# Edge walks of 416 steps, with the work between their halves spread and the edge-count comparisons in eight parts

### What does this kernel compute?

```python
xn = _layernorm(x)
x = x + gnn0(xn, src, dst) + mix0(xn)      # segment_sum(take(xn @ W, src), dst); attention, MLP of width 768
x = x + ffn0(_layernorm(x))                # 16 experts, 2 per token
xn = _layernorm(x)
x = x + gnn1(xn, src, dst) + mix1(xn)      # three times segment_max(h[src], dst); linear attention
x = x + ffn1(_layernorm(x))                # 8 experts, 2 per token
```

### Which lines change?

A turn is 26 steps with a ring of 13, and a walk has 16 turns: 5, one of its own between the halves, and 10 (without a second half, one at the end). The stores take seven and six slots. The work between the halves moves from `after` and `before` into `between(vec, n)`, called after each step n of the turn of its own. The digits of 104 steps are copied into PSUM as floats, and each comparison covers 26 of them: `is_low` after the steps 10, 13, 16 and 19, `is_high` after the next one. `Mlp0` uses two PSUM banks in place of three for its hidden layer, since bank 4 holds the digits, and its other pieces move to earlier step numbers. The wait for the normalisation's square root moves two or three steps behind its request.

```diff
-RING = 14
+RING = 13
 TURN = 2 * RING
-STORE = RING // 2
-TURNS = SLOTS * G
+PARTS = ((0, 7), (7, 6))
+TURNS = SLOTS * G + 1
 LANE = TURNS * TURN
 HOT = LANE // (G - 1)
+HOT_AT = (10, 13, 16, 19)
+HOT_STEP = HOT // len(HOT_AT)
...
             turn = 0
-            for w in work:
+            for n, w in enumerate(work):
                 w.before(engine, which)
+                if n == 1:
+                    between(turn, w)
+                    turn += 1
...
-                            pool.wait_ge(walked, i * TURN + (h * RING + j + 2 + 1))
+                            pool.wait_ge(walked, i * TURN + (h * RING + min(j + 2, RING) + 1))
...
+        self.digits = c.bank[4][:, 0:2 * HOT].rearrange("p (a n) -> p a n", a=2)
...
         if n == 8:
-            eng.wait_ge(self.counted, g + 1)
-            eng.tensor_tensor(self.is_low[:, :, :],
-                              self.low[:, part].unsqueeze(2).to_broadcast([P, HOT, LO]),
-                              c.count_up[:, 0:LO].unsqueeze(1).to_broadcast([P, HOT, LO]), ALU.is_equal)
-        if n == 18:
-            eng.tensor_tensor(self.is_high[:, :, :],
-                              self.dst[:, part].unsqueeze(2).to_broadcast([P, HOT, HI]),
-                              c.count_up[:, 0:HI].unsqueeze(1).to_broadcast([P, HOT, HI]),
+            eng.tensor_copy(self.digits[:, 0, :], self.low[:, part])
+            eng.tensor_copy(self.digits[:, 1, :], self.dst[:, part]).then_inc(self.digits_in, 1)
+        if n in HOT_AT:
+            k = HOT_AT.index(n)
+            at = slice(k * HOT_STEP, (k + 1) * HOT_STEP)
+            if k == 0:
+                eng.wait_ge(self.digits_in, g + 1)
+                eng.wait_ge(self.counted, g + 1)
+            eng.tensor_tensor(self.is_low[:, at, :],
+                              self.digits[:, 0, at].unsqueeze(2).to_broadcast([P, HOT_STEP, LO]),
+                              self.up[:, :].unsqueeze(1).to_broadcast([P, HOT_STEP, LO]), ALU.is_equal)
+        if n - 1 in HOT_AT:
+            k = HOT_AT.index(n - 1)
+            at = slice(k * HOT_STEP, (k + 1) * HOT_STEP)
+            eng.tensor_tensor(self.is_high[:, at, :],
+                              self.digits[:, 1, at].unsqueeze(2).to_broadcast([P, HOT_STEP, HI]),
+                              self.up[:, 0:HI].unsqueeze(1).to_broadcast([P, HOT_STEP, HI]),
                               ALU.is_equal).then_inc(self.hot, 1)
...
+    def between(self, eng, n):
+        c = self.c
+        heads = [(k, h) for k in range(KD) for h in range(P // HEAD0)]
+        if n == 0:
+            self.chain = Chain(eng, self.step)
+            eng.wait_ge(self.closed, 1)
+            for k, h in heads:
+                part = slice(h * HEAD0, (h + 1) * HEAD0)
+                at = k * P + h * HEAD0
+                last = eng.tensor_reduce(self.top[part, k:k + 1], self.sums[part, at:at + HEAD0], AX.X, ALU.max)
...
+        if n == 3:
+            eng.wait_ge(self.exp_ready, 1)
...
+        if n == 8:
+            eng.wait_ge(self.map_done, 1)
...
+    def between(self, eng, n):
+        self.kv.between(eng, n)
+        if n in (12, 14, 16, 18, 20):
+            last = self.stats(eng, 0, (n - 12) // 2)
...
+        if n == 23:
+            self.norm.scales(eng, Chain(eng, self.norm.step, 4), 0)
+        if n == 24:
             for j in range(J):
                 self.normalised(eng, 0, j)
...
-        if n in (42, 46, 50, 54, 55):
-            j = (42, 46, 50, 54, 55).index(n)
+        if n in (35, 38, 41, 44, 47):
+            j = (n - 35) // 3
...
-                        last = eng.matmul(c.bank[2 + n % 3][:, 0:HALF], self.w1[:, k, f * P:f * P + P],
+                        last = eng.matmul(c.bank[2 + n % 2][:, 0:HALF], self.w1[:, k, f * P:f * P + P],
```

More of the change, by code:

```diff
@@ L56 @@
 PER1 = P // HEAD1
-assert NT == G * J and NP % LO == 0 and EP >= E and LANE % (G - 1) == 0
+assert NT == G * J and NP % LO == 0 and EP >= E and LANE % (G - 1) == 0 and HOT % len(HOT_AT) == 0
 class Chain:
@@ L168, in vector @@
         self.moments(vec, step, g)
+        self.scales(vec, step, g)
     def moments(self, vec, step, g):
@@ L178, in moments, with scales @@
                                  op0=ALU.mult, op1=ALU.add).then_inc(self.var_ready, 1)
-        part = bass.ds(g * J, J)
+    def scales(self, vec, step, g):
+        m, part = self.m, bass.ds(g * J, J)
         vec.wait_ge(self.std_ready, g + 1)
@@ L438, in after, with between @@
         pass
+    def between(self, vec, n):
+        pass
 def edge_walk(c, name, table, reduce, work=None):
@@ L474, in edge_walk, with slots @@
         block = own.enter_context(nc.Block())
-        def slots(engine, which, group):
+        def slots(engine, which, group, between):
             for w in work:
@@ L488, in slots @@
                 w.after(engine, which)
+            if len(work) == 1:
+                between(turn, work[0])
         @block.gpsimd
@@ L517, in stage, with walk_turn @@
                 vec.tensor_copy(idx[:, h, :], c.src[:, bass.ds(at, RING)]).then_inc(idx_ready, 1)
-            def walk_turn(i, g, w, before):
+            def walk_turn(i, piece):
                 for h in range(2):
                     for j in range(RING):
-                        if j % STORE == 0:
-                            vec.wait_ge(stored[j // STORE], i * 32 + (h + 1) * 16)
+                        for q, (first, _) in enumerate(PARTS):
+                            if j == first:
+                                vec.wait_ge(stored[q], i * 32 + (h + 1) * 16)
                         vec.wait_ge(arrived[j], i * 32 + (h + 1) * 16)
@@ L529, in walk_turn @@
                                                  op0=join, op1=merge).then_inc(walked, 1)
-                        w.piece(vec, g, before + h * RING + j)
+                        piece(h * RING + j)
                     vec.wait_ge(walked, i * TURN + ((h + 1) * RING + CREDIT))
@@ L543, in group @@
                 for r in range(w.TURNS):
-                    walk_turn(i + r, g, w, r * TURN)
-            slots(vec, "vector", group)
+                    walk_turn(i + r, lambda n: w.piece(vec, g, r * TURN + n))
+            slots(vec, "vector", group, lambda i, w: walk_turn(i, lambda n: w.between(vec, n)))
             vec.memset(scanned[:, :, 0:1], nothing)
@@ L558, in _, with store_turns @@
         def _(sp):
+            def store_turns(i, turns):
+                for h in range(2 * turns):
+                    for q, (first, size) in enumerate(PARTS):
+                        at = h * RING + first
+                        sp.wait_ge(walked, i * TURN + (at + size + CREDIT))
+                        sp.dma_start(states[:, bass.ds(i * TURN + at, size), :],
+                                     state[:, first:first + size, :]).then_inc(stored[q], 16)
             def group(i, g, w):
                 w.turn(sp, "sync", g)
[L561 to L567, removed]
+                store_turns(i, w.TURNS)
+            slots(sp, "sync", group, lambda i, w: store_turns(i, 1))
             for q in range(2):
@@ L572, in _ @@
         def _(pe):
-            slots(pe, "tensor", lambda i, g, w: w.turn(pe, "tensor", g))
+            slots(pe, "tensor", lambda i, g, w: w.turn(pe, "tensor", g), lambda i, w: None)
             pe.wait_ge(walked, LANE + CREDIT)
@@ L585, in _ @@
         def _(act):
-            slots(act, "scalar", lambda i, g, w: w.turn(act, "scalar", g))
+            slots(act, "scalar", lambda i, g, w: w.turn(act, "scalar", g), lambda i, w: None)
             act.wait_ge(back, 1)
@@ L608, in buffers @@
         self.is_high = sb("is_high", [P, HOT, HI], BF16)
+        self.up = sb("count_up_f", [P, LO])
         self.none = sb("none", [P, LO], BF16)
@@ L621, in buffers @@
         self.before_rows = c.bank[5][0:HI, LO:LO + 1]
+        self.digits = c.bank[4][:, 0:2 * HOT].rearrange("p (a n) -> p a n", a=2)
+        self.digits_in = c.sem("count_digits_in")
         self.chain = None
@@ L631, in first @@
             eng.memset(self.zero[:, :], 0.0)
+            eng.tensor_copy(self.up[:, :], c.count_up[:, 0:LO])
             eng.memset(self.none[:, :], 0.0).then_inc(self.opened, 1)
@@ L646, in turn @@
         if which == "tensor":
-            eng.wait_ge(self.hot, g + 1)
             for k in range(HOT):
+                if k % HOT_STEP == 0:
+                    eng.wait_ge(self.hot, g * len(HOT_AT) + (k // HOT_STEP + 1))
                 last = eng.matmul(self.counts, self.is_high[:, k, :], self.is_low[:, k, :], start=False,
@@ L843, in after @@
             last.then_inc(self.map_done, 1)
[L844 to L865, removed]
         if which == "scalar":
@@ L876, in after @@
                      ).then_inc(self.attn_t_ready, 1)
+    def between(self, eng, n):
[8 more added lines that the diff above has]
+                last = eng.tensor_reduce(self.top[part, k:k + 1], self.sums[part, at:at + HEAD0], AX.X, ALU.max)
+            self.chain(last)
```

(69 more changed lines are left out.)

### What did one profiled run look like?

How to read it: one execution, slowest core, us unless ns; L and a number is a source line. 1 busy time by engine, 2 the same in 40 slices (tenths; PEclk the granted TensorE clock), 3 DMA queues, 4 the chain that set the end, 5 groups by cost and what they waited for, 6 DMA issues and landing times. The chain is left out here.

```text
span 3422.7 us, 33372 instructions
## 1 busy us (share of the span) xinstructions
PE 1546.8 (45%) x6396; PEld 1071.1 (31%) x6396; DVE 1477.7 (43%) x3661; ACT 482.5 (14%) x1295; POOL 2070.4 (60%) x2124
## 2 busy tenths in 40 slices
PE   3357554484995654456657700000573000044671
PEld 2124343373995332233334300000331000033660
DVE  5446555335122525555443334433544443446323
ACT  2002111121232311100002100000220000023120
POOL 3767777612553137777766777776377777740561
PEclk9668776766997557655556555555655555556795
DMA  6655555513546246666655666665266656620336
GB/s 229 230 196 177 182 181 173 176 63 101 160 128 194 98 147 220 227 209 218 206 190 171 203 210 204 207 210 179 85 208 203 210 200 210 208 94 33 123 119 211
DMA packets 239819, 598.42 MB, mean 175 GB/s; under 512 B 55158, under 2 KB 129684, under 8 KB 239764
## 3 DMA queue, kind: packets, MB, share of 16 engines
q0 software_dynamic: 98624, 268.04, 27.3%
q1 hardware_dynamic: 141140, 329.78, 25.9%
HBM read 331.42 MB, written 266.24 MB: 175 GB/s over the span
## 5 line engine op out<-in xcount | busy, mean ns | idle before, releaser
L527 DVE SCALAR_TENSOR_TENSOR walk_state<-walk_state,walk_mark,walk_ring 128x256 f32<-128x256 f32 x1680 | 813.1, 484 | 1016.3 <-DMA walk_ring<-a,walk_idx 620.6
L500 POOL DMA_INDIRECT walk_ring<-a,walk_idx x840 | 810.3, 965 | 306.9 <-issue 183.2
L500 POOL DMA_INDIRECT walk_ring<-z,walk_idx x420 | 457.3, 1089 | 194.2 <-issue 91.5
L500 POOL DMA_INDIRECT walk_ring<-h,walk_idx x420 | 410.2, 977 | 187.1 <-issue 98.2
L576 PE MATMUL bank<-ident,walk_state 128*128 128x128 f32 x8 | 2.5, 412 | 808.4 <-DVE walk_state L527 808.4
L576 PEld LDWEIGHTS bank<-ident,walk_state 128*128 128x128 f32 x8 | 1.1, 189 | 810.9 <-DVE walk_state L527 810.9
L1583 PE MATMUL bank<-experts_cols,experts_up_w 128*128 128x128 f32 x1496 | 195.5, 283 | 17.7 <-SPq L1548 9.4
L1583 PEld LDWEIGHTS bank<-experts_cols,experts_up_w 128*128 128x128 f32 x1496 | 184.5, 199 | 19.7 <-issue 16.2
L1600 PE MATMUL bank<-experts_down_w,experts_hidden 128*128 128x256 f32 x736 | 183.2, 387 | 0.1
L1641 DVE TENSOR_TENSOR experts_result<-bank,experts_down_b 128x256 f32<-128x256 f32 x120 | 50.9, 424 | 290.3 <-PE bank L1600 290.3
L1525 POOL DMA_INDIRECT expert_out<-experts_result,experts_idx x120 | 118.5, 987 | 90.4 <-DVE experts_result L1641 64.8
(11 more groups left out here) (386 smaller groups left out, 2697.6 us busy)
## 6 DMA issues: line engine op xcount, KB each, us to landing
state<-walk_state SPq DMA_DIRECT2D x240, 896.0 KB
walk_ring<-a,walk_idx POOLq DMA_INDIRECT x840, 3.0
walk_mix_cols<-z_cols SPq DMA_DIRECT2D x20, 640.0 KB, 6.9
finish_y_in<-expert_out SPq DMA_DIRECT2D x20, 640.0 KB
experts_up_w<-in_L_ffn_w SPq DMA_DIRECT2D x22, 512.0 KB, 8.0
experts_down_w<-in_L_ffn_w SPq DMA_DIRECT2D x22, 512.0 KB, 5.8
walk_ring<-z,walk_idx POOLq DMA_INDIRECT x420, 3.6
walk_ring<-h,walk_idx POOLq DMA_INDIRECT x420, 3.2
```

What stands on the lines that cost most here:

```text
L500: pool.indirect_dma_start(ring[:, j, :], None, table[:, :], bass.IndirectOffsetOnAxis(idx[:, h, j:j + 1], 0)).then_inc(arrived[j], 16)
L527: vec.scalar_tensor_tensor(out=state[:, j, :], in0=state[:, (j - 1) % RING, :], scalar=mark[:, h, j:j + 1], in1=ring[:, j, :], op0=join, o ...
```

### How fast was the old version?

| what | value |
|---|---|
| median of 3 executions | 3419.37 us |
| the profiled execution: its span | 3422.7 us |
| GpSimd (POOL) busy | 2070.4 us, 60% |
| VectorE (DVE) busy | 1477.7 us, 43% |
| TensorE (PE) busy | 1546.8 us, 45% |
| gathers of the walks (L500), 1680 in all | 1677.8 us busy |
| steps of the walks (L527), 1680 in all | 813.1 us busy, 484 ns each |

### Did it help?

The edit saved 2.3% of the run time.

The changed kernel takes 3337.3 us (median of 4, 3336.26 to 3339.76), the kernel before 3418.7 us (median of 4). The ratio is 0.9771 (95% interval 0.9755 to 0.9786): 81 us less, against 3338 us forecast. The profiled execution has a span of 3334.4 us.

The account below looks back on a forecast made before the run. The prediction took GpSimd to set the pace in the four edge walks, about 1.25 us per step. 3419 less 45, 17 and 20, plus 2, gave 3339 us; it predicted 3338 us, range 3322 to 3368.

Parts of the forecast that it names:

- 45 us of comparisons: Four edge walks: with digits in PSUM, comparisons stop holding GpSimd up; about 45 us go.
- 17 us in the middle of the first walk: Middle of the first walk: work that left 19 gathers missing, spread over a turn, gives back 17 us.
- 20 us of steps: Four walks: 420 steps become 416 in each; 16 times 1.25 us is 20 us saved.
- 2 us of added work: Digit copies, one more turn's boundaries, smaller ring, fewer MLP banks and crowded comparisons together cost 2 us.
- one pair of rows: Before the change: gather beside the 7.14 us comparison took 7.83 us; one inside a 0.74 us bank-operand operation kept 0.95.
- cutting in eight alone would not save them: Comparisons in the walks: eight parts without digits in PSUM would not save the about 45 us.
- the 5 us by which the pieces put the steps behind: Eight comparisons crowded into eleven steps: lag of about 5 us, inside the ring's dozen steps less some 3.5 us landing.
- The prediction's way to a slower kernel: Walks: comparisons still block, short pieces exhaust the smaller ring, each step costs 0.06 us more: 3430 us; chance slower 0.02.
- 3384: Walks: the time in us if the comparisons merely still block GpSimd; still faster than before.

### Why was the prediction right?

The forecast was 3338 us, from 3419 less 45 us of comparisons, 17 us in the middle of the first walk and 20 us of steps, plus 2 us of added work. The kernel took 3337.3 us, and each term was then measured by itself.

**The main cause: the comparisons no longer hold GpSimd.** In the walks GpSimd sets the pace, with 0.95 us for a gather's issue and 0.30 us to the next. In the kernel before, a gather issued beside the 7.14 us comparison took 7.83 us, and gathers of the first walk averaged 1089 ns; in the changed kernel they average 978 ns. Moving the digits to PSUM, with nothing else of the change but the banks and the float copies that this needs, took 45.3 us off (3370.8 against 3416.0 us, interval 41 to 52 us), with comparisons as long as ever. With float digits back in SBUF the gathers were held again, so the place counts and not the type.

The prediction had inferred this from one pair of rows, a held gather and one that kept its 0.95 us beside an operation with one operand in a bank, and set 45 us; that is what the runs show. The second row was a thin basis. The operation beside that gather had 0.27 us left when it started, and since held gathers end 0.82 us after the operation, a hold would have made it 1.09 us long in place of 0.95. The firm proof is the runs' 7 us comparisons from a bank, in two kernels, with 79 gathers started within them, each of 0.95 us.

The Trainium skill, "SBUF — State Buffer", section "SBUF: two separate sides", says that VectorE and GpSimd share a port pair, which whichever starts first takes as an exclusive lock for its whole instruction; VectorE takes it in its 2-port perf modes, and also with two SBUF inputs, but then only against a GpSimd operation that reads SBUF. The traces agree for the hold and for its end with the instruction: the held gather ended 0.83 us after the comparison. Which part of a gather's issue is held up, the reading of its indices or another, no run here shows. Nor does the order of the recorded starts decide: in three of the eight comparisons of the kernel before, the held gather had started 0.25 us ahead of the comparison, during VectorE's operation before it, as here:

```profile
346.13 0.42 DVE L1001 TENSOR_TENSOR x_acc<-x_acc,walk_x  x1
346.21 8.23 POOL L500 DMA_INDIRECT walk_ring<-z,walk_idx  x1 [0.30 <-issue]
346.46 7.15 DVE L658 TENSOR_TENSOR walk_is_low<-walk_dst_low,count_up 128x6720 bf16<-128x6720 int32 x1
```

**The step that failed: "cutting in eight alone would not save them".** With the eight parts kept and only the digits put back into SBUF, the kernel took 3355.0 us, 17 us above the changed one and not 45. Each short piece holds one gather at most, to 0.82 us beyond its end, and GpSimd issues between them; the part of a piece that falls on a gather already under way cost nothing there. The error did not move the total, since PSUM removes the hold whole, and with the bank kept and the comparisons whole the time was 3336.4 us, the same. Cutting and PSUM are two remedies for one cause: the bank suffices, the cut gives about half of it.

**The middle of the first walk, 17 us.** Before, VectorE did the softmax, the map and the first normalisation in one go, 31 us with no step, mostly waiting for ScalarE and TensorE. After the ring's lead was used up GpSimd waited once, for 17.6 us:

```profile
266.04 1.06 POOL L500 DMA_INDIRECT walk_ring<-z,walk_idx  x1 [17.56 <-DVE walk_state L527]
```

Done in one go again after step 12 of the added turn, this work cost 18 us (3355.7 us) with one wait of 16.9 us. Done in one go after the first step it cost 9 us in the median of a wide spread (3342 to 3358 us), uncertain by some 10 us, though the gathers of the walk took 18 us longer in the profiled execution; where the rest went is open. So the size holds at one place, and is neither confirmed nor ruled out at the other.

**The steps, 20 us.** Four walks of 4 steps less, 1.25 us each, were put at 20 us; with ring, turns and steps alone (and the MLP's pieces and banks as in the changed kernel) the kernel was 16 us faster, interval 13 to 25. In the profiled pair the second to fourth walks lost 26 us where 12 steps explain 15. The rest goes with a mean gather of 952 in place of 965 ns in the last two, and whether it belongs to the change stays open: in the run that changed only the source of the comparisons, whose last two walks are those of before, that mean was 959 ns, and with the ring of 13 it was 952 to 958 in six profiles.

**What was added.** The prediction put the copies, the added turn, two banks for the MLP and the crowded pieces at 2 us together, since the ring would cover the 5 us by which the pieces put the steps behind. No run measured the 2 us by itself. In the changed kernel GpSimd's one long wait near the start of the first walk was 6.3 us, where it had been 4.7 us. After the first 100 us of the kernel it never waited more than 0.3 us for a step, to the end of that walk (31.1 us in 102 such pauses).

The three parts measured apart, 45, 18 and 16 us, make 79 us, against 81 measured for the whole; each is uncertain by some 5 to 7 us, so that the sum comes this close is in part luck.

The prediction's way to a slower kernel (the hold stays, and short pieces exhaust the smaller ring) had no ground: the hold was gone, and even comparisons of 7 us between two steps, from the bank, left GpSimd no wait above 0.3 us in that stretch. Its price does not come out either. At 0.06 us more for each of 1664 steps it would be 100 us, and the 46 us from 3384 to its 3430 us need 0.03.

### What carries over to other kernels?

Where GpSimd issues gathers back to back and sets the pace, VectorE's long operations with two inputs in SBUF are paid for on GpSimd's clock: look for gathers as long as the operation beside them. Put one input into PSUM, which cost two copies of 0.26 us per group here, or cut the operation so that gathers can start in between; the first is whole, the second partial, and both together gave no more than the first. A chain between engines that stops the consumer for longer than the ring's lead can cost the whole excess (18 us at one place here, 9 at another), and when its links were placed between steps GpSimd's wait for it was gone.

### What did the runs show of the hardware?

A gather beside a VectorE operation with two SBUF inputs can be held until 0.82 us after the end of that operation. One that starts 0.14 us after the beginning of a 7.14 us comparison takes 7.83 us. Of those that start ahead of a comparison, three at 0.25 us ahead took 8.23 us, those at 0.38 us ahead or more were not held by it, and with the short pieces from SBUF those at 0.02 to 0.25 us ahead were not either; what decides between them stays open. The ones beside the 0.48 us steps take 1.0 to 1.2 us now and then, in place of 0.95, and this is the same hold: of the 75 gathers over 0.98 us in the first walk of the kernel before, 73 end 0.80 to 0.85 us after the end of a VectorE operation, for 59 of them a step; of the 345 others 43 do. In the changed kernel such longer gathers still add 12 us to the first walk. With one input in PSUM the comparison takes the same time (7.15 us for 6720 elements of a partition, 7.14 from SBUF), and no gather that starts within it is lengthened.
